# A precise float32 attention and MLP kernel: value products in two passes with high and low values side by side

## Chip, cores and metric

One core of a Trainium2 chip. The metric is the device time of one execution in microseconds; the median of three runs stands for the kernel.

## The reference

Two attention layers over the same context: 8 batches, 1024 tokens each, width 512, 16 heads of 32, and 64 context rows per batch.

```python
# layer 0
q = x @ Wq + bq;  k = inp @ Wk + bk;  v = inp @ Wv + bv
attn = softmax(q k^T / sqrt(32));  x = x + (attn v) @ Wo + bo
x = x + gelu(x @ W1 + b1) @ W2 + b2          # 512 -> 2048 -> 512
# layer 1: relu on q, k, v; causal mask; out = attn v + x; layer norm
```

## The kernel before, in words

**Precision.** Each float32 operand of a product is split into a high part in TensorE's rounded format (fp32r) and a low part, the rest. A product is then three passes: high by high, high by low, low by high. ScalarE mostly makes the high part (a copy), VectorE or GpSimd the low one (a subtraction).

**Tiling.** Tokens go in 16 tiles of 512. Activations lie transposed, with the features on the partitions in four chunks c of 128, so a chunk holds four heads. A full product of one chunk is 12 matmuls of 128x128 by 128x512.

**Stages.** The opening makes keys and values of both layers, stores them in DRAM (high and low), and takes tile 0 through attention. Then comes `over_periods` (L49). In a period of the first phase attention of tile `a` is interleaved by hand with the first half of the MLP of tile `m` = `a` - 1; there are 15 such periods, then one with the MLP alone. The second phase does the MLP's second half and the attention of layer 1 in the same manner. Each engine has a `body(second, a, m)` that writes out its own order, and semaphores tie them together; every queue runs in order.

**One period of the first phase on TensorE** (`body`, L1236), with `f` for `first` (MLP up, L1085), `t` for `then` (MLP down, L1107), `q` for `queries`, `s` for `score`, `T` for `turn` (eight transposes of the probabilities, L1187), `v` for `values` and `p` for `project`:

```
f0 f1 q0 f2 q1 f3 s0 t0 s1 q2 t1 T0 s2 q3 t2 T1 s3 t3 f4 v0 f5 v1 T2 f6 T3 f7 v2 v3 t4 p0 p1 t5 p2 p3 t6 t7
```

**The value product** (TensorE `values`, L1190; matmul L1204). Chunk c holds two pairs of heads, e = 0 and 1. The stationary tile `v_hl[:, part, c, e]` has the 64 context rows of two heads on the 128 partitions and their values in 64 of its 128 columns; the other 64 are zero. Six matmuls (two e, three passes) add up in one bank of PSUM, `acc[:, c % 2]`, so chunks alternate between two banks:

```python
for part, x in ((0, pT_hi), (0, pT_lo), (1, pT_hi)):
    mm = pe.matmul(acc[:, c % 2], v_hl[:, part, c, e], x[:, c % 2, e], ...)
```

It waits for the low probabilities of chunk c (`pT_lo_made`) and, from the third chunk on, for `v_done` n - 1, that is until the bank was read two chunks before. ScalarE copies the result to `xo_hi` (`values`, L548, copy L552), and VectorE makes `xo_lo` from it (`values`, L833, subtraction L844), one instruction each. `project` (L1208) then multiplies with `Wo`; its first chunk waits for `v_done` of all four, and VectorE adds the result to the residual (`add_attention`, L846).

**What stands around it.** `gelu` (ScalarE, L566) is two instructions, L572 and L578; `low_hidden` (VectorE, L759, L764) makes the low part from them, with both inputs in SBUF. `shift` is the maximum and the subtraction of a softmax (VectorE, L800, L802), `exps` the exponential (ScalarE, L538), `invert` the sum and reciprocal (VectorE, L811, L823), `normalise` the product with it (GpSimd, L382), `high_probs` and `low_probs` the split of the transposed probabilities (ScalarE L546, VectorE L830). `add_mlp` is VectorE's addition of an MLP result. The opening (L1307 on TensorE) has the same steps with key and value products (`kv_group`) between them; it splits the first half of `w1` on VectorE (L894) just ahead of its third `values`.

**SP** issues all loads and stores. `load_v` (L217) fills `v_hl` by 8 DMAs per batch of two tiles. At the last tile of the first phase it fetches the values of layer 1, then waits for the last projection (`w_ready`) and fetches the second half of `w1` (L229) and of `w2`.

Of the kernel before, what the change touches and what calls it, by code (L numbers as in the profile page):

```python
# [6 lines left out]
F32 = mybir.dt.float32  # L7
F32R = mybir.dt.float32r
# [13 lines left out]
S = 64  # L22
# [51 lines left out]
def build_layers(nc, io, persist, scratch):  # L74
# [31 lines left out]
    pT_lo = at("pT_lo", [P, 2, 2, N], F32R, base + 72 * KB)  # L106
    k_hl = at("k_hl", [P, 2, C, HC * S], F32R, base + 80 * KB)
    v_hl = at("v_hl", [P, 2, C, 2, P], F32R, base + 88 * KB)
    g_hi = at("g_hi", [P, 4, N], F32R, base + 96 * KB)
    g_lo = at("g_lo", [P, 4, N], F32R, base + 104 * KB)  # L110
    g_full = at("g_full", [P, 2, N], F32, base + 112 * KB)
# [30 lines left out]
    with ExitStack() as ctx:  # L142
# [38 lines left out]
        probs_ready, t_ready = sem("probs_ready"), sem("t_ready")  # L181
        pT_hi_made, pT_lo_made = sem("pT_hi_made"), sem("pT_lo_made")
        v_ready, v_done, o_hi_made = sem("v_ready"), sem("v_done"), sem("o_hi_made")
        w_ready, x1_made = sem("w_ready"), sem("x1_made")
        h_hi_made, h_lo_made = sem("h_hi_made"), sem("h_lo_made")
        f_ready, gelu_made, g_hi_made, g_lo_made = sem("f_ready"), sem("gelu_made"), sem("g_hi_made"), sem("g_lo_made")
# [19 lines left out]
        def _(sp):  # L206
# [9 lines left out]

            def load_v(layer, b):  # L217
                src = scratch["v"][layer].rearrange("l (b s) (c e g d) -> b e g s l c d", s=S, e=2, g=2, d=HD)[b]
                for e in range(2):
# [85 lines left out]
            def body(second, a, m):  # L305
                if not second:
# [7 lines left out]
                    if a is not None:  # L314
                        if not a.fixed or a.n >= 2:
                            sp.wait_ge(y_stored[a.u], 16 * a.half)
                        sp.dma_start(x_res[:, a.u], x0_dram[:, :, columns(a.n)]).then_inc(res_loaded[a.u], 16)
                        following = next_keys(second, a)
                        if following is not None:
                            sp.wait_ge(v_ready, 4 * a.n + 4)  # L320
                            load_v(*following)
                        if a.fixed and a.n == NT - 1:
                            sp.wait_ge(w_ready, 4 * NT)
                            load_w1(1)
                            for j in range(JH):
                                sp.dma_start(w2b_raw[:, j], io["w2"][(JH + j) * P:(JH + j + 1) * P, :]).then_inc(w2_loaded, 16)
                            sp.dma_start(wq1_raw[:], io["wq1"].rearrange("(c p) n -> p c n", p=P)).then_inc(late_loaded, 16)
# [38 lines left out]
        def _(pool):  # L366
# [5 lines left out]
            pool.memset(v_hl[:].bitcast(F32), 0.0).then_inc(kv_zeroed, 1)  # L372

            def split_x(n):
                for c in range(C):
# [48 lines left out]
            def body(second, a, m):  # L424
                if not second:
                    if a is not None:
                        for c in range(C):
                            normalise(a, c)
                        for c in range(C):
                            low_hidden_in(a, c)  # L430
                        if not (a.fixed and a.n == NT - 1):
# [72 lines left out]
        def _(act):  # L504
# [97 lines left out]
            def body(second, a, m):  # L602
# [20 lines left out]
                exps(a, 2)  # L623
                queries(second, a, 3)
                high_probs(a, 1)
                exps(a, 3)
                gelu(second, m, 4)
                if not second:
                    values(a, 0)
                gelu(second, m, 5)  # L630
                if not second:
                    values(a, 1)
                high_probs(a, 2)
                gelu(second, m, 6)
                high_probs(a, 3)
                gelu(second, m, 7)
                if not second:
                    if a is None:
# [6 lines left out]
                    values(a, 2)  # L645
                    values(a, 3)
                    for c in range(C):
                        hidden_in(a, c)
# [102 lines left out]
        def _(dve):  # L751
# [93 lines left out]

            def add_attention(a, c):  # L846
                if a is None:
# [48 lines left out]
            def body(second, a, m):  # L896
# [28 lines left out]
                add_mlp(second, m, 2)  # L925
                low_probs(a, 1)
                shift(second, a, 3)
                add_mlp(second, m, 3)
# [4 lines left out]
                values(second, a, 0)  # L933
                low_hidden(m, 5)
                values(second, a, 1)
                low_probs(a, 2)
                low_hidden(m, 6)
                low_probs(a, 3)
                low_hidden(m, 7)
                if not second:  # L940
                    values(second, a, 2)
                    values(second, a, 3)
                    add_mlp(second, m, 4)
                    add_attention(a, 0)
                    add_attention(a, 1)
                    add_mlp(second, m, 5)
# [116 lines left out]
        def _(pe):  # L1063
# [126 lines left out]
            def values(second, a, c):  # L1190
# [3 lines left out]
                pe.wait_ge(pT_lo_made, 2 * n + 2)  # L1194
                if c == 0 and a.u == 0:
                    pe.wait_ge(v_loaded, 128 * a.half + 128)
                if c < 2:
                    pe.wait_ge(q_read, n + 3)
                else:
# [36 lines left out]
            def body(second, a, m):  # L1236
# [16 lines left out]
                then(second, m, 2)  # L1253
                turn(second, a, 1)
                score(second, a, 3)
                then(second, m, 3)
                first(second, m, 4)
                values(second, a, 0)
# [4 lines left out]
                turn(second, a, 3)  # L1263
                first(second, m, 7)
                values(second, a, 2)
                if not second:
                    values(second, a, 3)
                    then(second, m, 4)
                    project(a, 0)
                    project(a, 1)  # L1270
                    then(second, m, 5)
                    project(a, 2)
                    project(a, 3)
                    then(second, m, 6)
                    then(second, m, 7)
                    return
                then(second, m, 4)
                values(second, a, 3)
                then(second, m, 5)
# [145 lines left out]
```

## Time and profile before

| | |
|---|---|
| median of 3 runs | 2640.06 us (2639.04 to 2645.56) |
| profiled execution | 2639.67 us |
| its span, first to last instruction | 2637.9 us |
| mean granted TensorE clock | 0.989 of full |
| chain of work that ended last | TensorE 82%, VectorE 5%, issue 4%, GpSimd 3%, ScalarE 3% |

In the profile PE is TensorE, DVE VectorE, ACT ScalarE, POOL GpSimd and SPq the DMA-issuing queue of SP. Times are microseconds from the start of the span. Matmuls are pipelined: a row shows 0.39 us for one while the next starts 0.227 us after it, so the step from start to start is what one costs. In a row of the timeline the square bracket holds the idle time ahead of it and what ended that. A row with x2 stands for two instructions in one stretch. In the rows of windows the columns are the stretch, its length, the busy time of PE, its weight loads, DVE, ACT and POOL with the number of instructions, the granted clock of TensorE (1.00 is 2.4 GHz, 0.50 is 1.2), and the share and rate of DMA.

### The profile page before, as it was taken

What the parts mean: (1) busy time and instruction counts of PE and PEld (TensorE: products, weight loads), DVE (VectorE), ACT (ScalarE), POOL (GpSimd) and SP (SyncE); (2) the same over time, 40 slices, a digit from 0 to 9 for tenths busy, and PEclk for the clock granted to TensorE, in tenths of its full rate; (3) what the DMA queues carried; (4) which work ended last, traced back from release to release, by engine and by line L of the source; (5) the groups of instructions that cost most, each with busy time, mean ns of one, the idle gap of its engine ahead of it and who ended that gap; (6) DMA issues with size and microseconds to landing.
All of it is one profiled execution on the core that took longest, in us unless ns stands there. A gap on an engine that the chain in (4) does not pass through costs nothing.

```text
span 2637.9 us, 33931 instructions
## 1 busy us (share of the span) xinstructions
PE 2546.4 (97%) x12488; PEld 2132.3 (81%) x12488; DVE 1359.1 (52%) x1923; ACT 1078.7 (41%) x1571; POOL 872.4 (33%) x601
## 2 busy tenths in 40 slices
PE   7899999999999999999999999999999999999995
PEld 5688888888888888888888888888888888888874
DVE  3565444554445554455532656555556555555564
ACT  3444333343333433333433444444444444444433
POOL 4412212122222122221212344543444445444445
PEclk8899999999999999999999999999999999999998
DMA  5422221122220222211242121111212111121200
GB/s 201 153 88 80 81 88 39 50 80 85 84 76 14 80 85 84 81 33 55 69 164 88 48 68 44 46 52 64 72 64 72 48 50 53 48 72 64 72 17 32
DMA packets 149706, 187.32 MB, mean 71 GB/s; under 512 B 56929, under 2 KB 65377, under 8 KB 149602
## 3 DMA queue, kind: packets, MB, share of 16 engines
q1 hardware_dynamic: 149602, 185.78, 21.9%
q8 instruction: 83, 1.36, 0.2%
q14 instruction: 21, 0.17, 0.0%
HBM read 110.25 MB, written 75.50 MB: 70 GB/s over the span
## 4 chain that ended last, share of the span: by engine, by line
PE 82%; DVE 5%; issue 4%; POOL 3%; ACT 3%; DMA 1%; SPq 1%; POOLq 0%; DVEq 0%; ACTq 0%
PE mlp L1085 27%; PE mlp L1107 20%; PE acc L1132 11%; PE acc L1220 7%; PE acc L1204 6%; PE turned L1187 3%; PE scores L1169 2%; DVE probs L802 2%; DVE row_max L800 2%; PE scores L1173 2%; PE scores L1171 2%; POOL q_lo L391 1%; PE scores L1165 1%; PE acc L1233 1%; POOL probs L382 1%
## 5 line engine op out<-in xcount | busy, mean ns | idle before, releaser
L764 DVE TENSOR_TENSOR g_lo<-g_full,g_hi 128x512 fp32r<-128x512 f32 x256 | 209.2, 817 | 564.6 <-ACT g_hi L578 564.5
L382 POOL TENSOR_TENSOR probs<-probs,row_inv 128x1024 f32<-128x1024 f32 x128 | 244.5, 1910 | 641.4 <-DVE row_inv L823 539.6
L572 ACT ACTIVATE g_full<-mlp,bias 128x512 f32<-128x512 f32 x256 | 176.3, 689 | 422.9 <-PE mlp L1085 422.8
L538 ACT ACTIVATE probs<-probs 128x1024 f32<-128x1024 f32 x128 | 135.5, 1058 | 334.5 <-DVE probs L802 334.5
L778 DVE TENSOR_TENSOR x_res<-mlp,x_res 128x512 f32<-128x512 f32 x192 | 132.3, 689 | 255.1 <-PE mlp L1107 254.6
L387 POOL TENSOR_TENSOR h_lo<-x_res,h_hi 128x512 fp32r<-128x512 f32 x64 | 82.5, 1289 | 425.0 <-ACT h_hi L564 425.0
L395 POOL TENSOR_TENSOR xo_lo<-x_res,xo_hi 128x512 fp32r<-128x512 f32 x64 | 82.7, 1292 | 389.0 <-ACT xo_hi L586 389.0
L1132 PE MATMUL acc<-xo_hi,wq_hi 128*128 128x512 f32 x512 | 202.3, 395 | 2.9 <-POOL xo_lo L395 2.9
L1085 PE MATMUL mlp<-h_hi,w1b_hi 128*128 128x512 f32 x512 | 203.5, 398 | 0.0
L1107 PE MATMUL mlp<-g_hi,w2b_hi 128*128 128x512 f32 x512 | 202.4, 395 | 0.3
L1132 PE MATMUL acc<-xo_lo,wq_hi 128*128 128x512 f32 x512 | 202.1, 395 | 0.0
L1085 PE MATMUL mlp<-h_hi,w1a_hi 128*128 128x512 f32 x512 | 202.0, 394 | 0.0
L1132 PE MATMUL acc<-xo_hi,wq_lo 128*128 128x512 f32 x512 | 201.0, 392 | 0.0
L1107 PE MATMUL mlp<-g_hi,w2a_hi 128*128 128x512 f32 x512 | 199.8, 390 | 0.3
L1107 PE MATMUL mlp<-g_hi,w2b_lo 128*128 128x512 f32 x512 | 199.9, 390 | 0.0
L1107 PE MATMUL mlp<-g_lo,w2b_hi 128*128 128x512 f32 x512 | 199.8, 390 | 0.0
L1085 PE MATMUL mlp<-h_hi,w1b_lo 128*128 128x512 f32 x512 | 199.7, 390 | 0.0
L1107 PE MATMUL mlp<-g_lo,w2a_hi 128*128 128x512 f32 x512 | 199.6, 390 | 0.0
L1107 PE MATMUL mlp<-g_hi,w2a_lo 128*128 128x512 f32 x512 | 199.5, 390 | 0.0
L1085 PE MATMUL mlp<-h_hi,w1a_lo 128*128 128x512 f32 x512 | 199.5, 390 | 0.0
L1085 PE MATMUL mlp<-h_lo,w1b_hi 128*128 128x512 f32 x512 | 199.4, 389 | 0.0
L1085 PE MATMUL mlp<-h_lo,w1a_hi 128*128 128x512 f32 x512 | 199.4, 389 | 0.0
(137 smaller groups left out, 5922.5 us busy)
## 6 DMA issues: line engine op xcount, KB each, us to landing
x_in<-in_xT SPq DMA_DIRECT2D x16, 1024.0 KB, 7.1
x_res<-in_xT SPq DMA_DIRECT2D x16, 1024.0 KB, 12.8
x_hi_scratch<-h_hi SPq DMA_DIRECT2D x16, 1024.0 KB, 9.7
x_lo_scratch<-h_lo SPq DMA_DIRECT2D x16, 1024.0 KB, 11.6
y_scratch<-x_res SPq DMA_DIRECT2D x16, 1024.0 KB, 4.7
h_hi<-x_hi_scratch SPq DMA_DIRECT2D x16, 1024.0 KB, 5.8
h_lo<-x_lo_scratch SPq DMA_DIRECT2D x16, 1024.0 KB, 8.4
x_res<-y_scratch SPq DMA_DIRECT2D x16, 1024.0 KB, 5.5
```

The lines of the kernel that those rows point to most:

```text
L382: pool.tensor_tensor(p3, p3, row_inv[:, c % 2].unsqueeze(2).to_broadcast([P, HEADS, S]), ALU.mult).then_inc(probs_ready, 1)
L387: pool.tensor_tensor(h_lo[:, c], x_res[:, a.u, c], h_hi[:, c], ALU.subtract).then_inc(h_lo_made, 1)
L395: pool.tensor_tensor(xo_lo[:, c], x_res[:, m.u, c], xo_hi[:, c], ALU.subtract).then_inc(x2_lo_made, 1)
L538: act.activation(probs[:, c % 2], probs[:, c % 2], ACT.Exp, scale=SCALE).then_inc(exp_made, 1)
L572: act.activation(g_full[:, j % 2], mlp[:, j % 2], ACT.Gelu_apprx_tanh, bias=b1[:, JH * second + j:JH * second + j + 1]).then_inc(gelu_made, 1)
L764: dve.tensor_tensor(g_lo[:, j % 4], g_full[:, j % 2], g_hi[:, j % 4], ALU.subtract).then_inc(g_lo_made, 1)
L778: dve.tensor_tensor(x, mlp[:, g % 2], x, ALU.add).then_inc(y_made, 1)
L1085: mm = pe.matmul(mlp[:, j % 2], w[:, j, c], x[:, c], start=(i == 0), stop=(i == 11))
L1107: mm = pe.matmul(mlp[:, g % 2], w[:, j, c * P:(c + 1) * P], x[:, jj], start=(i == 0), stop=(i == 11))
L1132: mm = pe.matmul(acc[:, c % 2], w[:, k, c * P:(c + 1) * P], x[:, k], start=(i == 0), stop=(i == 11))
L1204: mm = pe.matmul(acc[:, c % 2], v_hl[:, part, c, e], x[:, c % 2, e], start=(i == 0), stop=(i == 5))
L1220: mm = pe.matmul(acc[:, c % 2], w[:, k, c * P:(c + 1) * P], x[:, k], start=(i == 0), stop=(i == 11))
```

## The change

In the first phase the stationary tile carries the high values in the 64 columns that were used and the low values in the 64 that were zero. Two passes (high and low probabilities) then give high and low products in one go, the low ones on the other 64 partitions; the product of low by low comes along. Each e has its own bank, so a chunk takes both banks of `acc`. ScalarE copies each half (64 partitions); VectorE subtracts and then adds the other half from the other partitions, for each e. TensorE waits for `v_done` of the chunk before (`v_done` n), and for the first chunk for the fourth `q_read`. The `values` steps move on all three engines, and on TensorE the order of `then` 4 and 5 and the projections; the opening's order stays. Layer 1 keeps its three passes and `v_hl`; GpSimd fills that tile with zeros again at the switch, ahead of its loads.

```diff
 # SP: load_v, layer 0
+ col = (2 * (part ^ e) + g) * HD
+ sp.dma_start(v_cols[g * S:(g + 1) * S, :, e, col:col + HD], src[e, g][:, part])   # 8 of them
 # SP: body, at the switch
  sp.wait_ge(v_ready, 4 * a.n + 4)
+ if a.fixed and a.n == NT - 1:
+     sp.wait_ge(v_rezeroed, 1)
  load_v(*following)
 # POOL: body, last tile, after low_hidden_in
+ pool.wait_ge(v_ready, 4 * NT)
+ pool.memset(v_hl[:].bitcast(F32), 0.0).then_inc(v_rezeroed, 1)
 # ACT: values
- act.activation(xo_hi[:, c], acc[:, c % 2], ACT.Copy).then_inc(o_hi_made, 1)
+ for e in range(2):
+     rows = slice(64 * e, 64 * e + 64)
+     act.activation(xo_hi[rows, c], acc[rows, e], ACT.Copy).then_inc(o_hi_made, 1)
 # DVE: values, layer 0
- dve.wait_ge(o_hi_made, 4 * a.n + c + 1)
- dve.tensor_tensor(xo_lo[:, c], acc[:, c % 2], xo_hi[:, c], ALU.subtract).then_inc(v_done, 1)
+ for e in range(2):
+     rows, other = slice(64 * e, 64 * e + 64), slice(64 - 64 * e, 128 - 64 * e)
+     count = 8 * a.n + 2 * c + e + 1
+     low = xo_lo[rows, c].bitcast(F32)
+     dve.wait_ge(o_hi_made, count)
+     dve.tensor_tensor(xo_lo[rows, c], acc[rows, e], xo_hi[rows, c], ALU.subtract).then_inc(o_step, 1)
+     dve.wait_ge(o_step, count)
+     mm = dve.tensor_tensor(xo_lo[rows, c], acc[other, e], low, ALU.add)
+ mm.then_inc(v_done, 1)
 # PE: values, layer 0
+ if c == 0:
+     pe.wait_ge(q_read, n + 4)
+ else:
+     pe.wait_ge(v_done, n)
+ for e in range(2):
+     pe.matmul(acc[:, e], v_cols[:, c, e], pT_hi[:, c % 2, e], start=True, stop=False)
+     mm = pe.matmul(acc[:, e], v_cols[:, c, e], pT_lo[:, c % 2, e], start=False, stop=True)
+ mm.then_inc(v_ready, 1)
```

The orders from the last score on, before (-) and after (+), in the first phase:

```diff
 # TensorE
-s3 t3 f4 v0 f5 v1 T2 f6 T3 f7 v2 v3 t4 p0 p1 t5 p2 p3 t6 t7
+s3 v0 t3 f4 v1 T2 f5 v2 T3 f6 f7 v3 t4 t5 p0 p1 p2 p3 t6 t7
 # ScalarE (high_probs, exps, gelu, values)
-hp1 exp3 g4 v0 g5 v1 hp2 g6 hp3 g7 v2 v3
+hp1 v0 exp3 g4 v1 hp2 g5 v2 hp3 g6 g7 v3
 # VectorE (low_probs, shift, add_mlp, invert, low_hidden, values, add_attention)
-lp1 sh3 am3 inv3 lh4 v0 lh5 v1 lp2 lh6 lp3 lh7 v2 v3 am4 aa0 aa1 am5 aa2 aa3 am6 am7
+lp1 sh3 v0 am3 inv3 lh4 v1 lp2 lh5 v2 lp3 lh6 lh7 v3 am4 am5 aa0 aa1 aa2 aa3 am6 am7
```

## Rows read from the trace of the kernel before

**Rows 1.** The page, part 1: busy time and share of the span of each engine
```profile
PE 2546.4 (97%) x12488; PEld 2132.3 (81%) x12488; DVE 1359.1 (52%) x1923; ACT 1078.7 (41%) x1571; POOL 872.4 (33%) x601
```

**Rows 2.** Busy time of each engine in one period of the first phase
```profile
371.00:451.67 80.67, 80.21 (x392) 67.30 (x392) 39.92 (x52) 31.07 (x46) 17.60 (x12) 1.00 0.20 66
```

**Rows 3.** Timeline of PE, that period (start, length, engine, line, operation)
```profile
409.05 0.40 PE L1107 MATMUL mlp<-g_hi,w2a_hi 128*128 128x512 f32 x1
...
414.51 0.39 PE L1204 MATMUL acc<-pT_hi,v_hl 128*128 128x512 f32 x1
...
415.87 0.39 PE L1085 MATMUL mlp<-h_hi,w1a_hi 128*128 128x512 f32 x1
...
419.96 1.04 PE L1187 MATMUL turned<-ident,probs 128*128 128x128 f32 x8
420.76 0.48 PE L1085 MATMUL mlp<-h_hi,w1a_hi 128*128 128x512 f32 x1
```

**Rows 4.** Timeline of DVE, the same stretch
```profile
410.85 1.23 DVE L802 TENSOR_TENSOR probs<-scores,row_max 128x1024 f32<-128x1024 f32 x1
412.00 0.75 DVE L780 SCALAR_TENSOR_TENSOR x_res<-mlp,bias,x_res 128x512 f32<-128x512 f32 x1
413.20 1.22 DVE L811 TENSOR_REDUCE row_sum<-probs 128x16 f32<-128x1024 f32 x1 [0.46 <-ACT probs L538]
414.45 0.25 DVE L823 RECIPROCAL row_inv<-row_sum 128x16 f32<-128x16 f32 x1
416.10 1.14 DVE L764 TENSOR_TENSOR g_lo<-g_full,g_hi 128x512 fp32r<-128x512 f32 x1 [1.39 <-ACT g_hi L578]
417.16 0.68 DVE L844 TENSOR_TENSOR xo_lo<-acc,xo_hi 128x512 fp32r<-128x512 f32 x1
...
421.40 1.28 DVE L830 TENSOR_TENSOR pT_lo<-turned,pT_hi 128x512 fp32r<-128x512 f32 x2
```

**Rows 5.** Timeline of POOL, the same stretch
```profile
414.79 1.91 POOL L382 TENSOR_TENSOR probs<-probs,row_inv 128x1024 f32<-128x1024 f32 x1 [4.89 <-DVE row_inv L823]
```

**Rows 6.** Timeline of all engines, second phase, where POOL leads DVE by 0.16 us
```profile
1510.55 1.30 POOL L402 TENSOR_TENSOR x_sum<-x_res 128x512 f32<-128x512 f32 x1
...
1510.71 1.68 DVE L764 TENSOR_TENSOR g_lo<-g_full,g_hi 128x512 fp32r<-128x512 f32 x1 [1.35 <-ACT g_hi L578]
```

**Rows 7.** Timeline of PE and DVE in the opening
```profile
87.29 0.39 PE L1204 MATMUL acc<-pT_hi,v_hl 128*128 128x512 f32 x1
...
92.69 0.63 DVE L844 TENSOR_TENSOR xo_lo<-acc,xo_hi 128x512 fp32r<-128x512 f32 x1
...
103.12 5.55 DVE L894 TENSOR_TENSOR w1a_lo<-w1a_raw,w1a_hi 128x2048 fp32r<-128x2048 f32 x2
108.59 1.27 DVE L844 TENSOR_TENSOR xo_lo<-acc,xo_hi 128x512 fp32r<-128x512 f32 x2
...
110.01 0.77 PE L1220 MATMUL acc<-xo_hi,wo_hi 128*128 128x512 f32 x1 [5.27 <-DVE xo_lo L844]
```

**Rows 8.** Gaps of PE near the end of the run, and TensorE's clock by the microsecond
```profile
2568.88 0.77 PE L1132 MATMUL acc<-xo_hi,wq_hi 128*128 128x512 f32 x1 [2.88 <-POOL xo_lo L395]
...
2582.86 0.51 PE L1165 MATMUL scores<-neg_r,ones_r 128*128 128x512 f32 x1 [2.58 <-DVE probs L802]
...
2568.00:2569.00 1.00, 0.12 (x1) 0.15 (x1) 0.72 (x6) 0.00 (x0) 1.00 (x2) 0.59 0.00 0
2575.00:2576.00 1.00, 1.00 (x6) 0.81 (x5) 0.00 (x0) 0.97 (x3) 0.20 (x1) 0.99 0.00 0
2583.00:2584.00 1.00, 1.00 (x8) 0.95 (x9) 0.06 (x1) 0.91 (x1) 1.00 (x1) 1.00 0.00 0
```

**Rows 9.** Timeline at the switch of layers: SP's loads of w1, ACT's split of it
```profile
1335.95 5.33 SPq L229 DMA_DIRECT2D w1b_raw<-in_w  x8
...
1353.54 3.70 ACT L518 ACTIVATE w1b_hi<-w1b_raw 128x2048 fp32r<-128x2048 f32 x2
```

More of the change, by code:

```diff
@@ L108, in build_layers @@
     v_hl = at("v_hl", [P, 2, C, 2, P], F32R, base + 88 * KB)
+    v_cols = at("v_cols", [P, C, 2, P], F32R, base + 88 * KB)
     g_hi = at("g_hi", [P, 4, N], F32R, base + 96 * KB)
@@ L218, in load_v @@
                 src = scratch["v"][layer].rearrange("l (b s) (c e g d) -> b e g s l c d", s=S, e=2, g=2, d=HD)[b]
+                if layer == 0:
+                    for e in range(2):
+                        for g in range(2):
+                            for part in range(2):
+                                col = (2 * (part ^ e) + g) * HD
+                                sp.dma_start(v_cols[g * S:(g + 1) * S, :, e, col:col + HD].bitcast(F32),
+                                             src[e, g][:, part]).then_inc(v_loaded, 16)
+                    return
                 for e in range(2):
@@ L371, in _ @@
             pool.memset(k_hl[:].bitcast(F32), 0.0)
-            pool.memset(v_hl[:].bitcast(F32), 0.0).then_inc(kv_zeroed, 1)
+            pool.memset(v_cols[:].bitcast(F32), 0.0).then_inc(kv_zeroed, 1)
             def split_x(n):
@@ L430, in body @@
                             low_hidden_in(a, c)
+                        if a.fixed and a.n == NT - 1:
+                            pool.wait_ge(v_ready, 4 * NT)
+                            pool.memset(v_hl[:].bitcast(F32), 0.0).then_inc(v_rezeroed, 1)
                         if not (a.fixed and a.n == NT - 1):
@@ L625, in body @@
                 high_probs(a, 1)
+                if not second:
+                    values(a, 0)
                 exps(a, 3)
@@ L628, in body @@
                 if not second:
-                    values(a, 0)
+                    values(a, 1)
+                    high_probs(a, 2)
                 gelu(second, m, 5)
                 if not second:
-                    values(a, 1)
-                high_probs(a, 2)
-                gelu(second, m, 6)
+                    values(a, 2)
+                else:
+                    high_probs(a, 2)
+                    gelu(second, m, 6)
                 high_probs(a, 3)
+                if not second:
+                    gelu(second, m, 6)
                 gelu(second, m, 7)
@@ L644, in body @@
                         split_high(wq1[0], wq1_raw, 1, wq1_hi_made)
-                    values(a, 2)
                     values(a, 3)
@@ L927, in body @@
                 shift(second, a, 3)
+                if not second:
+                    values(second, a, 0)
                 add_mlp(second, m, 3)
@@ L932, in body @@
                 low_hidden(m, 4)
-                values(second, a, 0)
-                low_hidden(m, 5)
+                if second:
+                    values(second, a, 0)
+                    low_hidden(m, 5)
                 values(second, a, 1)
                 low_probs(a, 2)
-                low_hidden(m, 6)
+                if not second:
+                    low_hidden(m, 5)
+                    values(second, a, 2)
+                else:
+                    low_hidden(m, 6)
                 low_probs(a, 3)
+                if not second:
+                    low_hidden(m, 6)
                 low_hidden(m, 7)
                 if not second:
-                    values(second, a, 2)
                     values(second, a, 3)
                     add_mlp(second, m, 4)
+                    add_mlp(second, m, 5)
                     add_attention(a, 0)
                     add_attention(a, 1)
-                    add_mlp(second, m, 5)
                     add_attention(a, 2)
@@ L1196, in values @@
                     pe.wait_ge(v_loaded, 128 * a.half + 128)
+                if not second:
+                    if c == 0:
+                        pe.wait_ge(q_read, n + 4)
+                    else:
+                        pe.wait_ge(v_done, n)
+                    for e in range(2):
+                        pe.matmul(acc[:, e], v_cols[:, c, e], pT_hi[:, c % 2, e], start=True, stop=False)
+                        mm = pe.matmul(acc[:, e], v_cols[:, c, e], pT_lo[:, c % 2, e], start=False, stop=True)
+                    mm.then_inc(v_ready, 1)
+                    return
                 if c < 2:
@@ L1255, in body @@
                 score(second, a, 3)
+                if not second:
+                    values(second, a, 0)
+                    then(second, m, 3)
+                    first(second, m, 4)
+                    values(second, a, 1)
+                    turn(second, a, 2)
+                    first(second, m, 5)
+                    values(second, a, 2)
+                    turn(second, a, 3)
+                    first(second, m, 6)
+                    first(second, m, 7)
+                    values(second, a, 3)
+                    then(second, m, 4)
+                    then(second, m, 5)
+                    for c in range(C):
+                        project(a, c)
+                    then(second, m, 6)
+                    then(second, m, 7)
+                    return
                 then(second, m, 3)
@@ L1265, in body @@
                 values(second, a, 2)
[L1266 to L1276, printed above, removed]
                 then(second, m, 4)
```

1 line of the change is left out of this document (added).

## Prediction

> **What bounds the kernel now.** I read the page first: TensorE is busy for 97% of the span and no other engine for much over half [rows 1]. Then one period of the first phase (one body of the loop, 80.85 us apart, 15 of them): TensorE is busy for all but half a microsecond of it and VectorE for half of it [rows 2]. So a matmul taken away in that phase is time gained, provided that nothing new makes TensorE wait; and any new wait is lost in full, because TensorE has no later idle time in which to catch up. Then I walked through the middle of one period, in order of time, on each engine. The reader is to see there how short the work is on TensorE that stands between one `values` step and the next, and how long the chain on ScalarE and VectorE is that has to fit behind it.
>
> **What is removed.** Six value matmuls take 415.87 - 414.51 = 1.36 us, so 0.227 each [rows 3]. Each `values` call loses two: 0.45 us, four calls a tile make 1.81 us, and 16 tiles 29.0 us. That is all that the change can bring; 15 of the tiles lie in the periods, the first in the opening.
>
> **What is added.** A value tile now fills both banks of `acc`, so `values(c+1)` can't start until VectorE has finished reading tile c (the wait on `v_done` n). VectorE does four instructions where it did one, in two dependent pairs. The trace has none on 64 partitions. The nearest row is the same subtraction on 128, 0.68 us [rows 4]; bounds are the full price and half of it, and I take the full one, since each partition still streams 512 elements. A dependent step starts 0.03 us after the end of the one before (413.20 + 1.22 to 414.45), an independent one 0.07 ahead of that end (410.85 + 1.22 to 412.00) [rows 4]. One `values` step is then 0.72 + 0.61 + 0.72 + 0.61, about 2.67 us from start to start, in place of 0.61. ScalarE's second copy (0.5 us) lies beside this.
>
> **The walk, in the times of that period.** All is unchanged until the last score ends at 409.05 [rows 3].
> - TensorE: values 0 to 409.97, then `then` 3 and `first` 4, 2.72 us each, to 415.41.
> - VectorE: the last shift's subtraction ends at 412.07 [rows 4]; values 0 from 412.01 to 414.76. TensorE wants this for values 1 at 415.41: no wait. Then the addition of `then` 3 (0.75) and `invert` 3 (1.22 + 0.03 + 0.25), to 416.84. GpSimd's product starts 0.09 later, as before (414.70 to 414.79) [rows 4, 5]: 416.93 to 418.84.
> - ScalarE: behind `first` 4 come its gelu and the copy, and the low half is due on VectorE 1.59 after the end of `first` 4 (414.51 to 416.10) [rows 3, 4]: at 417.00.
> - Here two things collide. This low half reads two tiles in SBUF while GpSimd works. At 416.10 it took 1.14 us and ended 0.54 after GpSimd's product [rows 4, 5], one of 15 such pairs. With GpSimd only 0.16 us ahead it took 1.68 us and ended 0.54 after GpSimd's end again [rows 6]. So at 417.00, 0.07 behind GpSimd, it would end at 418.84 + 0.54 = 419.38.
> - VectorE: values 1 from 419.31, then both `low_probs` of chunk 2 (1.28) [rows 4] end at 423.26. TensorE resumes 0.14 later (a rate seen at the end of the opening's long wait: 108.59 + 1.27 to 110.01) [rows 7]: 423.40.
> - TensorE in the meantime: values 1 (0.91), the turn (0.80) and `first` 5 (2.81; turn and first matmul as at 419.96 and 420.76) [rows 3] reach 419.93, where values 2 should start.
>
> **The new wait is 3.5 us a period.** Behind it in TensorE's queue stands the rest of the period, none of which can go ahead. After it, values 2 to `first` 7 give the other engines 7 us, and values 3 finds its inputs ready. Last, `then` 4 and 5 (5.4 us) hide the four VectorE steps of values 3, with some 1 us to spare. The four projections in a row cost nothing: a bank is read in 0.75 us behind a 2.72 us neighbour. Net per period: 3.47 - 1.81 = +1.66 us; times 15 = **+25 us**.
>
> **The opening** keeps its order and had two banks to run ahead with. Values 1 began at 87.29, before VectorE read values 0 at 92.69 [rows 7]. Now it starts at 92.69 + 2.67 + 0.14 = 95.5, and turn 2, the low probabilities, the next turn and the low half of `w1` (103.12 before) follow some 4 us late. Then values 2 is read (108.59 before) in 2.7 us, values 3 starts only after that, takes 0.9 + 0.2 + 0.6, and is read in another 2.7; before, both took 1.27. The projections, at 110.01 before [rows 7], start 4 + 2.7 + 1.8 + 2.7 - 1.3 = 10 us later. Bounds 7 (if half of the first delay is hidden) and 13 (if the slower clock of such waits is paid here too). I take **+10**.
>
> **The clock.** A wait can also lower TensorE's clock. After a solid stretch, 2.88 us of idle sufficed at the end of the run: clock 0.59 in that microsecond, half (1.2 GHz) after it and back at 2.4 by 2575, some 6 us of which half is lost, 3 us. After 2.58 us of idle it stayed at full [rows 8]. Mine is 3.5 by starts, 3.3 as the trace counts idle, longer than both, but between full blocks of matmuls. Between 0 and 3 us for each period I take 1 (half of them at 2): **+15**, bounds 0 and 46.
>
> **At nothing:** the first fill with zeros is half as long and off the path. At the switch of layers the queue of SP now waits for GpSimd's four low halves and a new memset before its 8 loads of v; those loads, 5.2 us, and the memset move `w1`'s second half, issued from 1335.95, by about 10 us. ScalarE wants it at 1353.54 and TensorE only 50 us after the issue [rows 9]; without that cover it would cost up to 2 us, once. The other 64 loads of v in the first phase keep their number and size.
>
> **Sum.** 2639.67 (the profiled execution; the median is 2640.06, so it stands for it) + 10 + 25 + 15 = 2689.7, forecast **2690 us**, chance 0.50. Without the loss of clock this case gives 2675, with it everywhere 2721.
>
> **Rivals.**
> *VectorE comes first in the race.* GpSimd's lead at 417 is only 0.07 us by my walk. If anything holds it back (a dependent step that costs 0.05 more, four times), the low half goes first at 0.69 us. Then values 1 ends at 420.3, the low probabilities at 421.57, and values 2 starts at 421.71: a wait of 1.78 for 1.81 saved. The total is 2640 + 10 = **2650**, chance 0.35. For it: the small margin. Against: the second phase, where 0.16 was enough for GpSimd [rows 6]. The Trainium skill, SBUF — State Buffer, section "SBUF: two separate sides", says of the pair of ports shared by these engines that whichever "starts first gets the pair for the whole instruction". By that rule a change of sign in the lead moves the sum from 2690 to 2650, nothing in between; the trace agrees for GpSimd first [rows 4 to 6], and no row shows the other order with this product.
>
> *The half-height steps are cheap.* If one on 64 partitions took half of 0.68 us, values 0 would be over at 413.4, GpSimd at 417.5, and the low half at 418.0. Values 1 and the low probabilities would end by 420.6, the wait would be 0.8 and each period gain 1.0: -15, and the opening +7, so some **2630**, faster. It decides at a step of about 0.5 us. Chance 0.07: no row has a half-height step. The Trainium skill, VectorE: DVE Perf Modes, section on the TRN2 errata, gives (N + 151)/0.96 ns for an fp32 `tensor_tensor` with N the free size alone, 691 ns at 512; by that the step keeps its full price and this case falls. The subtraction of 128 partitions agrees with it at 0.68 to 0.69 [rows 4].
>
> *The wait is longer still*, with the clock lost each time and the opening at 13: above 2715, chance 0.08. That the matmuls are not really saved can't be: the two passes are written out.
>
> **How the numbers follow.** About 0.3% (8 us) is what a measurement of this kernel tells from no change. The range 2645 to 2718 takes in the forecast's case with its clock terms from 0 to nearly all, and most of the second; below lie the cheap steps and a fringe. The forecast's own range is 2672 to 2718. Faster by over 0.3%: 0.06 (most of the cheap case). Within it: 0.14, the lower part of the second case, 2640 to 2648, and little else. Slower: 0.80.
>
> **What would show it.** Right: 128 fewer matmuls; in each period of the first phase one idle gap of TensorE before the third `values`, put down to `pT_lo`, near 3.3 us; a low half there of about 2.4 us with GpSimd just ahead; half clock after some gaps; a projection in the opening that starts near 120. Wrong: a gap under 2 us with the low half at 0.69 (second case); VectorE steps on 64 partitions of 0.35 us; a wait before values 1 or before the projections in the steady periods, which I take to be covered by 0.6 and 1 us.

## The result, and the profile after

The changed kernel takes **2655.85 us** (median of 5 runs, 2655.34 to 2656.22), against 2640.06 (of five as well): ratio 1.0056, 95% interval 1.0042 to 1.0071. It is slower, as forecast, but by 16 us and not by 50. The profiled execution took 2656.16 us; its span is 2654.4, 16.5 over the span before.

The page, part 1 (busy time and share of the span of each engine):

```profile
PE 2523.7 (95%) x12360; PEld 2107.9 (79%) x12360; DVE 1484.2 (56%) x2115; ACT 1116.4 (42%) x1635; POOL 880.2 (33%) x602
```

TensorE has 128 matmuls less and is busy for 22.7 us less than in [rows 1], and its share of the chain that ended last falls from 82% to 75%, while VectorE's rises from 5% to 11%. The matmuls are saved; the time went into waits. The waits of TensorE (line, releaser, us in total, times, longest):

```profile
PE acc L1240 <- DVE pT_lo L852: 25.5, 15, 1.7
...
PE acc L1240 <- DVE xo_lo L872: 15.8, 2, 8.2
...
PE acc L1267 <- DVE xo_lo L872: 3.6, 1, 3.6
...
PE mlp L1122 <- DVE x_res L800: 2.4, 2, 1.3
```

The 15 waits for `pT_lo` are one in each period of the first phase, ahead of the third `values`. One period, from the second score to that of the next, to be laid beside [rows 2]:

```profile
402.52:483.54 81.02, 78.88 (x384) 65.95 (x385) 47.76 (x65) 33.40 (x51) 18.24 (x12) 1.00 0.19 65
```

It lasts 81.02 us where it lasted 80.85, and TensorE is idle for 2.1 us of it (1.68 before the third `values`, 0.46 before the second score, which was there before). Its timeline in the middle of that period:

```profile
425.98 0.39 PE L1240 MATMUL acc<-pT_hi,v_cols 128*128 128x512 f32 x1
...
426.89 1.04 PE L1224 MATMUL turned<-ident,probs 128*128 128x128 f32 x8
...
432.38 0.50 PE L1240 MATMUL acc<-pT_hi,v_cols 128*128 128x512 f32 x1 [1.68 <-DVE pT_lo L852]
```

Values 1 start at 425.98, turn 2 at 426.89; `first` 5 behind it would end near 430.5, and values 2 start at 432.38, 1.9 us late by starts, 1.68 as the trace counts idle. The clock stays at full. VectorE in the same stretch [rows 4 is its counterpart]:

```profile
421.41 1.22 DVE L824 TENSOR_TENSOR probs<-scores,row_max 128x1024 f32<-128x1024 f32 x1
422.55 0.68 DVE L870 TENSOR_TENSOR xo_lo<-acc,xo_hi 64x512 fp32r<-64x512 f32 x1
423.26 0.69 DVE L872 TENSOR_TENSOR xo_lo<-acc,xo_lo 64x512 fp32r<-64x512 f32 x1
423.96 0.69 DVE L870 TENSOR_TENSOR xo_lo<-acc,xo_hi 64x512 fp32r<-64x512 f32 x1
424.69 0.69 DVE L872 TENSOR_TENSOR xo_lo<-acc,xo_lo 64x512 fp32r<-64x512 f32 x1
425.41 0.75 DVE L802 SCALAR_TENSOR_TENSOR x_res<-mlp,bias,x_res 128x512 f32<-128x512 f32 x1
...
427.32 0.25 DVE L845 RECIPROCAL row_inv<-row_sum 128x16 f32<-128x16 f32 x1
427.56 0.69 DVE L786 TENSOR_TENSOR g_lo<-g_full,g_hi 128x512 fp32r<-128x512 f32 x1
428.17 0.68 DVE L870 TENSOR_TENSOR xo_lo<-acc,xo_hi 64x512 fp32r<-64x512 f32 x1
...
431.04 1.29 DVE L852 TENSOR_TENSOR pT_lo<-turned,pT_hi 128x512 fp32r<-128x512 f32 x2
```

And GpSimd:

```profile
427.65 2.37 POOL L394 TENSOR_TENSOR probs<-probs,row_inv 128x1024 f32<-128x1024 f32 x1 [7.19 <-DVE row_inv L845]
```

The reader is to see two things. First, the four steps of values 0 run from 422.55 to 425.38, and the addition behind them starts at 425.41: a chunk costs 2.86 us from start to start, not the 2.67 of the forecast. Only the first of them starts ahead of the end of the step before it. The two dependent starts come 0.03 and 0.04 us behind an end, as forecast; the two independent ones, forecast 0.07 ahead of an end, come 0.01 and 0.03 behind it, and that is the difference. Second, it is as large as the margin of the race: the low half of the gelu (427.56) now starts 0.09 *ahead* of GpSimd's product (427.65), takes its plain 0.69 us, and it is GpSimd that is slowed, to 2.37.

In 12 of the 15 periods the lead is 0.08 or 0.09 us. In the first, the second and the last both start within 0.01 us of each other. The low half kept its 0.69 us there too, but no sum could have told so:

```profile
265.50 2.46 POOL L394 TENSOR_TENSOR probs<-probs,row_inv 128x1024 f32<-128x1024 f32 x1 [7.19 <-DVE row_inv L845]
265.50 0.69 DVE L786 TENSOR_TENSOR g_lo<-g_full,g_hi 128x512 fp32r<-128x512 f32 x1
```

The opening, on VectorE and on TensorE [rows 7]:

```profile
92.59 0.62 DVE L870 TENSOR_TENSOR xo_lo<-acc,xo_hi 64x512 fp32r<-64x512 f32 x1
...
107.14 4.48 DVE L923 TENSOR_TENSOR w1a_lo<-w1a_raw,w1a_hi 128x2048 fp32r<-128x2048 f32 x2
111.54 0.67 DVE L870 TENSOR_TENSOR xo_lo<-acc,xo_hi 64x512 fp32r<-64x512 f32 x1
...
117.22 0.68 DVE L870 TENSOR_TENSOR xo_lo<-acc,xo_hi 64x512 fp32r<-64x512 f32 x1 [2.85 <-ACT xo_hi L569]
```

```profile
95.51 0.77 PE L1240 MATMUL acc<-pT_hi,v_cols 128*128 128x512 f32 x1 [8.18 <-DVE xo_lo L872]
...
114.51 0.77 PE L1240 MATMUL acc<-pT_hi,v_cols 128*128 128x512 f32 x1 [7.58 <-DVE xo_lo L872]
...
120.20 0.76 PE L1267 MATMUL acc<-xo_hi,wo_hi 128*128 128x512 f32 x1 [3.64 <-DVE xo_lo L872]
```

Values 1 start at 95.51 (forecast 95.5), the projections at 120.20, 10.2 us later than before (forecast 10). Between the two, errors of about 1 us cancel. The split of `w1` begins 4.0 us late as forecast, but takes 4.48 us in place of 5.55. From the start of values 3 (114.51) to their first reading (117.22) it is 2.7 us and not 1.8, with TensorE's clock at half (granted 0.50 from 115 to 117). The rest is mostly the longer chunk, twice.

The account of the span: opening 10.1 (the second scores of the first period start at 159.51, at 149.46 before), 15 periods 2.3, and in the second phase, whose code is unchanged, two short waits, 1.6 us each with their slower restart. This is one of them, then the loads of instructions that the trace shows around each of the two (DMA queue, number of loads, MB, share of the 16 DMA engines; 1891 to 1900, and 2196 to 2204):

```profile
1897.37 0.49 PE L1122 MATMUL mlp<-h_hi,w1b_hi 128*128 128x512 f32 x1 [1.07 <-DVE x_res L800]
```

```profile
q8 instruction: 3, 0.05, 2.9%
```

```profile
q8 instruction: 3, 0.05, 3.2%
```

Both waits are for the first matmul of an iteration of the second phase's loop on TensorE, the third and the fifth of six. VectorE's addition, which the row names, is not what they are for: `first` 0 waits for an earlier one (over by 1893.4), and the loads of its operands, issued by 1882, take 8.6 us. In these two iterations instructions are loaded again in this queue, in the second, fourth and sixth none are, and in the kernel before none from 1810 to 2490. In all 14 traces of this case it is the same: each of these waits (23 in 11 kernels) ends 4.3 to 4.9 us behind the start of a pair of such loads, and the three kernels without the wait (before, experiments 1 and 3) have no such pair there. That the wait is for the code is thus shown by what goes together, not by an edit. Why some kernels load their loop again and others do not is open.

The last 0.8 us come at the end of the run. Together 16.4 of 16.5.

### The profile page after: what moved, and what is told of

Its sections match the earlier page's. It is cut to its first block, busy times and chain, and to the rows that moved or that the text cites. A ratio compares the mean times of both kernels' runs of the same rounds, so it can differ in the third digit from the quotient of the medians.

```text
span 2654.4 us, 33933 instructions
## 1 busy us (share of the span) xinstructions
PE 2523.7 (95%) x12360; PEld 2107.9 (79%) x12360; DVE 1484.2 (56%) x2115; ACT 1116.4 (42%) x1635; POOL 880.2 (33%) x602
## 4 chain that ended last, share of the span: by engine, by line
PE 75%; DVE 11%; issue 5%; ACT 3%; POOL 3%; DMA 1%; SPq 1%; POOLq 0%; DVEq 0%; ACTq 0%
PE mlp L1122 24%; PE mlp L1144 19%; PE acc L1169 11%; PE acc L1267 7%; PE acc L1251 3%; PE turned L1224 2%; DVE probs L824 2%; DVE row_max L822 2%; PE scores L1206 2%; PE scores L1210 1%; PE scores L1208 1%; DVE pT_lo L852 1%; POOL q_lo L403 1%; DVE xo_lo L870 1%; PE scores L1202 1%
## 5 line engine op out<-in xcount | busy, mean ns | idle before, releaser
L394 POOL TENSOR_TENSOR probs<-probs,row_inv 128x1024 f32<-128x1024 f32 x128 | 251.3, 1963 | 676.7 <-DVE row_inv L845 573.8
L786 DVE TENSOR_TENSOR g_lo<-g_full,g_hi 128x512 fp32r<-128x512 f32 x256 | 202.2, 790 | 484.3 <-ACT g_hi L595 484.0
```

Source lines behind the costliest of these rows:

```text
L394: pool.tensor_tensor(p3, p3, row_inv[:, c % 2].unsqueeze(2).to_broadcast([P, HEADS, S]), ALU.mult).then_inc(probs_ready, 1)
L786: dve.tensor_tensor(g_lo[:, j % 4], g_full[:, j % 2], g_hi[:, j % 4], ALU.subtract).then_inc(g_lo_made, 1)
```

## The experiments

Each was timed beside the kernel before, on the same chip, and ratios are to that kernel. The chip was one for experiments 1 to 4, another for 5 to 8, and the first again for 9 and 10. Of the last two, on a third, one execution each stands.

**1. `invert` 3 ahead of the addition: who comes first at the low half.**

```diff
 # DVE body, first phase
  values(second, a, 0)
- add_mlp(second, m, 3)
  invert(second, a, 3)
+ add_mlp(second, m, 3)
```

> The changed kernel with one swap on VectorE: in the first phase invert 3 stands ahead of the addition of then 3, so GpSimd's product starts some 0.7 us earlier, ahead of the low half of the gelu. Theory (the two engines exclude each other while this low half runs, and the order of their starts made the difference between the forecast and the measured time): the low half, due at the same time, takes about 1.8 us in place of 0.69, the values step behind it starts 1.1 to 1.2 us later, TensorE's wait before the third values goes from 1.7 to 2.9 us as the trace counts it, 15 times, +17 us: about 2673 us, and up to 2719 if the clock falls after each such wait (2.83 and 2.88 us were enough elsewhere). Rival (the lock is not what matters, the DVE chain is as long anyway): low half 0.69 us, wait 1.7, 2656 us.

Measured 2698.37 us, ratio 1.0232 (1.0215 to 1.0249). VectorE, GpSimd and TensorE in one period, then TensorE's clock (columns as in [rows 2]) behind the first of these waits and at 443:

```profile
434.38 1.88 DVE L786 TENSOR_TENSOR g_lo<-g_full,g_hi 128x512 fp32r<-128x512 f32 x1
```

```profile
433.81 1.91 POOL L394 TENSOR_TENSOR probs<-probs,row_inv 128x1024 f32<-128x1024 f32 x1 [6.54 <-DVE row_inv L845]
```

```profile
440.38 0.50 PE L1243 MATMUL acc<-pT_hi,v_cols 128*128 128x512 f32 x1 [2.90 <-DVE pT_lo L852]
```

```profile
191.83:194.83 3.00, 3.00 (x19) 2.58 (x18) 2.07 (x3) 2.27 (x4) 0.00 (x0) 1.00 0.00 0
443.00:444.00 1.00, 1.00 (x4) 0.81 (x4) 0.99 (x2) 0.94 (x2) 0.00 (x0) 0.50 0.00 0
```

GpSimd leads by 0.57 us (0.56 to 0.66 over the periods), the low half takes 1.88 us and ends 0.54 after GpSimd's end, and the wait is 2.81 to 2.91 us in all 15 periods, 43.2 us in total against 25.5. The theory holds: who starts first at the low half sets the wait. The rest is the clock: behind 14 of the 15 waits TensorE ran for a while at half (1.2 GHz), not behind the first. The span grew by 41.5 us, of which 17.7 are wait; as the two short waits of the second phase (3.2 us) are absent here, some 27 us are lost clock, 1.8 for each of the 15 waits. So this is the branch that I had forecast for the change itself. Its time lies 8 us over the 2690, but its parts differ: the waits are shorter than the 3.3 us of the forecast, and the loss of clock is 27 us and not 15.

**2. Without VectorE's additions** (the low-value products are computed but not added).

```diff
- dve.tensor_tensor(xo_lo[rows, c], acc[rows, e], xo_hi[rows, c], ALU.subtract).then_inc(o_step, 1)
- dve.wait_ge(o_step, count)
- mm = dve.tensor_tensor(xo_lo[rows, c], acc[other, e], low, ALU.add)
+ mm = dve.tensor_tensor(xo_lo[rows, c], acc[rows, e], xo_hi[rows, c], ALU.subtract)
```

> The changed kernel without VectorE's two additions of the low-value products (that part of the product is left out). Theory (VectorE's chain values 1 and low probabilities 2 sets the third values): the values step falls from 2.86 to 1.2 us; GpSimd's product then comes some 1.6 us earlier and ahead of the low half, which gets 0.9 us longer, so the wait falls from 1.87 to about 0.5 by starts, and the opening's delay from 10 to about 5 us: 2655.9 - 20 - 5 = about 2630 us. Rival (each of the four steps costs little, the wait is that for both banks to be copied by ScalarE): the wait stays near 1.7 us and the time near 2650.

Measured 2635.42 us, ratio 0.9986 (0.9977 to 0.9996). The wait is 0.57 to 0.7 us, the projections of the opening start at 115.4. VectorE at the low half of a period:

```profile
419.29 1.09 DVE L786 TENSOR_TENSOR g_lo<-g_full,g_hi 128x512 fp32r<-128x512 f32 x1 [1.45 <-ACT g_hi L595]
420.30 1.38 DVE L869 TENSOR_TENSOR xo_lo<-acc,xo_hi 64x512 fp32r<-64x512 f32 x2
421.71 1.29 DVE L852 TENSOR_TENSOR pT_lo<-turned,pT_hi 128x512 fp32r<-128x512 f32 x2
```

The chain on VectorE is the bound, as the theory says, but the time came out 5 us above its 2630: two steps take 1.41 us, not 1.2, which makes 3 of the 5. And again the low half, 1.4 us behind GpSimd's start, is slowed (1.09).

**3. The new order alone**, with the arithmetic of before: its three `body` functions with the orders of the change.

> The kernel before (three passes, two alternating banks, one step on VectorE) with only the new order of all three engines in the first phase. Theory (the new order by itself costs nothing and brings nothing, the loss is in the exchange of one bank for two and one step for four): 2640 us within 3, no wait of TensorE before any values. Rival (part of the loss is the order: four projections in a row, values spread out): 2643 or more with a wait in each period.

Measured 2638.91 us, ratio 1.000 (0.9991 to 1.001), with no wait before any `values`. The order costs nothing by itself, and the four projections in a row do not either.

**4. The new arithmetic alone**, in the old order of all three engines.

> The changed kernel with the old order of all three engines in the first phase (two passes, both banks, four steps). Theory (each values must wait until VectorE has done 2.9 us on the one before): waits before the second (about 2 us) and the fourth values (3.8), before turn 3 (about 1) and before the projections (about 1.2), together some 8 us against 1.8 saved: +93 us over the kernel before, and 10 from the opening, 2745 us, up to 2775 if the waits of nearly 4 us also lower the clock. Rival (the order does not matter much, other work covers): under 2680.

Measured 2772.18 us, ratio 1.051 (1.0492 to 1.0527). Its waits (columns as above):

```profile
PE acc L1227 <- DVE xo_lo L867: 104.7, 32, 8.2
...
PE turned L1211 <- DVE pT_lo L847: 10.0, 15, 0.7
```

The new order is what keeps the change from costing 5%. The waits before the second (1.8) and fourth `values` (4.1) are near what was expected, the one before turn 3 is a bit shorter (0.7), and the one expected before the projections (1.2) did not come in any period. So it is 6.6 us a period and not 8. That the time is still at the upper end of what was expected is the clock (0.973 in the mean).

**5 to 7. What holds the third `values`: the banks or the queue?** Experiment 5 has only the order of chunk 2's probabilities changed, 6 only the banks, 7 both.

```diff
 # 5 and 7, on ACT (DVE likewise, low_probs before values)
- values(a, 1)
  high_probs(a, 2)
+ values(a, 1)
 # 6 and 7: odd chunks into the scores' banks
+ def value_bank(rows, c, e):
+     if c % 2 == 0:
+         return acc[rows, e]
+     return scores[rows, 2 * e:2 * e + 2].rearrange("p b n -> p (b n)")
 # PE values
- else: pe.wait_ge(v_done, n)
+ elif c == 1: pe.wait_ge(shifted, n + 3)
+ else: pe.wait_ge(v_done, n - 1)
```

> The changed kernel with one swap on ScalarE and VectorE: high and low probabilities of chunk 2 stand ahead of values 1. The third values needs both. Theory (VectorE has to do both between the low half of the gelu and the third values, in whichever order, 1.2 + 2.9 us): the same wait of 1.7 us, now put down to xo_lo (v_done) in place of pT_lo, 2656 us within 3. Rival (only the low probabilities' place in the queue is at fault): the wait falls under 0.3 us and the time to about 2630.

Measured 2656.27 us, ratio 1.007 (1.0053 to 1.0087). The wait is as long and has another name (15 times in the periods, 2 in the opening):

```profile
PE acc L1242 <- DVE xo_lo L872: 41.1, 17, 8.2
```

> The changed kernel with odd value chunks in the two banks of the scores, which are free between the last shift and the next tile's scores, so a values step waits only for the reading of the chunk two before; orders as in the change. Theory (low probabilities 2 stand behind values 1 in VectorE's queue): the wait before the third values stays 1.7 us in each period, and only the opening gets shorter, by 2 to 4 us of its 10: 2652 us. Rival (the lack of a second pair of banks by itself makes the wait): 2625.

Measured 2655.41 us, ratio 1.0063 (1.0046 to 1.008). The periods are as expected. The opening was a miss: it gains 0.6 us, not 2 to 4. Its waits only move:

```profile
PE acc L1248 <- DVE pT_lo L857: 25.7, 15, 1.7
...
PE acc L1275 <- DVE xo_lo L877: 10.6, 1, 10.6
...
PE turned L1229 <- DVE pT_lo L857: 7.2, 1, 7.2
```

The projections start at 119.57, behind VectorE's chain of eight steps, whatever the banks. 

> Both together: odd chunks in the scores' banks, and the probabilities of chunk 2 ahead of values 1. Theory: now neither values 1 nor the queue holds the third values; the low probabilities end at about 1.2 us after the low half of the gelu, before TensorE needs them, no wait in the periods, each gains the whole 1.8 us: 15 times 1.8 = 27 us under the kernel before, plus the opening's delay of 6 to 9: 2619 to 2622 us. Rival (four VectorE steps a chunk overload VectorE, so a wait comes up elsewhere, before the fourth values or the projections): over 2635.

Measured **2622.73 us**, ratio 0.9938 (0.9922 to 0.9955), just above the 2619 to 2622 of the theory. No wait before any `values` is left in the periods, and one period is

```profile
397.16:476.20 79.04, 78.58 (x385) 66.05 (x385) 47.60 (x65) 33.26 (x51) 18.23 (x12) 1.00 0.20 67
```

1.81 us under the 80.85 of before. Neither half of this edit is worth anything measurable; both together bring 33 us against experiments 5 and 6. The rule of two conditions is plain here: the third `values` waits for the later of two things that one engine does one after the other.

**8. The same, with the opening reordered as well**: chunk 2's probabilities ahead of values 1 there, and values 2 and 3 ahead of the split of `w1`'s first half.

> The same, and in the opening the probabilities of chunk 2 ahead of values 1, and values 2 and 3 ahead of the split of the first half of w1 on ScalarE and VectorE. Theory (the opening's delay is VectorE's chain behind the split): the projections there start near 112 in place of 120, the delay falls to about 2 to 4 us: 2614 to 2618 us. Rival (the split comes too late for the first MLP product or stalls the projections): no better than without it.

Measured **2617.68 us**, ratio 0.9917 (0.9901 to 0.9934): faster than both kernels. The opening still has a wait of 6.8 us before the projections and one of 4.3 before a turn, and its projections start at 113.51 (expected 112), 3.5 us later than before the change.

**9. Both subtractions first, then both additions.**

```diff
  for e in range(2):
      dve.tensor_tensor(... subtract).then_inc(o_step, 1)
+ for e in range(2):
      dve.wait_ge(o_step, 8 * a.n + 2 * c + e + 1)
      mm = dve.tensor_tensor(... add)
```

> The changed kernel with VectorE's four steps of a chunk in another order: both subtractions, then both additions, so no step waits for the one just before it. Theory (a dependent pair costs the overlap of two starts, and the race at the low half is what decides): the step falls from 2.86 to about 2.5 us, so GpSimd's product starts some 0.3 to 0.4 us earlier, now ahead of the low half, which grows to about 2.1 us; the faster VectorE makes the kernel slower: the wait before the third values goes from 1.7 to about 2.8 us, +17 us and a loss of clock as in the swap of invert and addition, 2673 to 2698 us. Rival (shorter steps simply shorten the wait): 2656 - 15 * 0.38, and 1 in the opening, 2649 us.

Measured 2660.42 us, ratio 1.0076 (1.006 to 1.0092). Neither theory nor rival came about, since both took the four steps to get shorter. They do not:

```profile
423.25 1.40 DVE L868 TENSOR_TENSOR xo_lo<-acc,xo_hi 64x512 fp32r<-64x512 f32 x2
424.68 1.39 DVE L873 TENSOR_TENSOR xo_lo<-acc,xo_lo 64x512 fp32r<-64x512 f32 x2
426.10 0.75 DVE L802 SCALAR_TENSOR_TENSOR x_res<-mlp,bias,x_res 128x512 f32<-128x512 f32 x1
```

Two steps take 1.40 us and four 2.85, though none depends on the one just before. So a dependent pair is not what costs the overlap. In two of the 15 periods, though, the race went the other way, in the second and the last, which in the change itself are two of the three with both starts within 0.01 us. VectorE, GpSimd and TensorE in the second:

```profile
264.49 2.44 DVE L786 TENSOR_TENSOR g_lo<-g_full,g_hi 128x512 fp32r<-128x512 f32 x1
```

```profile
264.48 1.91 POOL L394 TENSOR_TENSOR probs<-probs,row_inv 128x1024 f32<-128x1024 f32 x1 [7.18 <-DVE row_inv L845]
```

```profile
271.05 0.50 PE L1241 MATMUL acc<-pT_hi,v_cols 128*128 128x512 f32 x1 [3.46 <-DVE pT_lo L852]
```

GpSimd started 0.01 us ahead, the low half took 2.44 us in place of 0.69, and the wait was 3.46 in place of 1.70. The last period is its like: 0.01 us, 2.44 us and a wait of 3.45 that ends at 1326.00. These two are what the forecast had for every period (a low half of 2.4 us, a wait of 3.3). TensorE's clock behind the first and behind the second of them:

```profile
273.00:274.00 1.00, 1.00 (x7) 0.83 (x6) 0.97 (x2) 0.97 (x2) 0.00 (x0) 1.00 0.00 0
...
1328.00:1329.00 1.00, 1.00 (x5) 0.90 (x4) 0.97 (x2) 0.97 (x3) 0.00 (x0) 0.50 0.06 16
```

It stayed at full behind one and fell to half behind the other, so the length of a wait alone does not tell what the clock does.

**10. The same edit on the best version.**

> The best version so far (odd chunks in the scores' banks, probabilities of chunk 2 ahead, opening reordered) with the same order of VectorE's steps. Theory (here the third values waits for the low probabilities of chunk 2 only, which come straight behind the low half of the gelu): the low half again gets about 1.4 us longer, its low probabilities end at most 0.1 us before or after TensorE needs them, so the periods stay as they are or lose up to 0.5 us each, and the opening gains 1 us: 2616 to 2624 us. Rival (a shorter chain is a gain everywhere): 2613 to 2616.

Measured 2620.23 us, ratio 0.9921 (0.9908 to 0.9935), not to be told from experiment 8. As the steps are no shorter, it tests neither theory nor rival.

**11 and 12. Why the half steps do not overlap.** Two subtractions of 256 columns without additions (the rest of the low part is left out), once on partitions 0 to 63 and once on all 128. One execution of each stands.

```diff
+ rows, cols = slice(0, 64), slice(256 * e, 256 * e + 256)      # 128 in experiment 12
+ mm = dve.tensor_tensor(xo_lo[rows, c, cols], acc[rows, e, cols], xo_hi[rows, c, cols], ALU.subtract)
```

> The kernel without the additions, with VectorE's two subtractions of a chunk both on partitions 0 to 63, each on 256 of the 512 columns (the rest of the low part is left out). It measures how two short steps follow each other. Theory A (a step on half the partitions lets nothing start before its end): the second starts at or after the end of the first, as with the halves of the change. Theory B (it is the move from partitions 0 to 63 to 64 to 127 that costs the overlap): the second starts 0.07 us ahead of the end of the first. About 2630 us in both.

> The same on all 128 partitions, 256 columns each (the addition is left out here too, and columns get the product of one bank only). Theory A and B both: the second step starts 0.07 us ahead of the end of the first, as the full steps of the kernel before do. If it does not, the shorter row and not the height is what costs the overlap. About 2630 us.

Measured 2624.23 and 2623.76 us (about 2630 expected). On 64 partitions:

```profile
418.32 0.75 DVE L870 TENSOR_TENSOR xo_lo<-acc,xo_hi 64x256 fp32r<-64x256 f32 x2 [0.41 <-ACT xo_hi L569]
418.99 1.27 DVE L852 TENSOR_TENSOR pT_lo<-turned,pT_hi 128x512 fp32r<-128x512 f32 x2
```

Two steps of 0.41 us in 0.75, and the next starts 0.08 before their end; on 128 partitions it is the same to 0.01. So theory A falls. What is left is theory B: in the change each step has an input or its output start at another partition (0 or 64) than in the step before. It is left by elimination: no run has a step of 64 partitions and all 512 columns behind one on the same partitions. The Trainium skill, VectorE: DVE Perf Modes, section "Two Vector instructions with no wait between them", says that an instruction whose input or output starts in another quadrant (32 partitions) than the last one in that memory starts only when every earlier one has finished. By that rule the first step of a chunk is free and the three others and the instruction behind them are held; the trace agrees at each of the five (422.55 is 0.08 ahead of an end; 423.96, 424.69 and 425.41 are 0.01 to 0.04 behind one; so is 423.26, and it and 424.69 are dependent as well). It agrees in experiment 9 too, where none of the four is dependent on the one just before and three are still held, and in 11 and 12, where by the rule neither step is.

## Why the prediction was right or wrong

- *What is removed*: right. 128 matmuls, and experiment 7 returns it: without waits the periods lose the 1.8 us each (80.85 to 79.04).
- *What is added*: four steps at the full price, 0.69 us each on 64 partitions, was right. **The step that failed** is "an independent one 0.07 ahead of that end", the two terms of 0.61 in 0.72 + 0.61 + 0.72 + 0.61. It was read from steps that all start at partition 0 (there it holds; the row says 0.08). In the change the independent steps start 0.01 to 0.03 us behind an end, as their operands start at another partition, so these terms are 0.70 and 0.72 and a chunk is 2.86 and not 2.67 us. The rule of the Trainium skill's VectorE: DVE Perf Modes that stands with experiments 11 and 12 says so, and I did not use it.
- *The walk*: it put GpSimd's product 0.07 us ahead of the low half. With the longer chunk on VectorE it is 0.09 behind (0.08 to 0.09 in 12 periods, under 0.01 in three). A small error in a term thus turned a branch: the low half 0.69 in place of 2.4 us, the wait 1.9 in place of 3.5. The mechanism of the branch was right: experiment 1 brings it about in every period, and two periods of experiment 9 have sizes near the forecast's (a low half of 2.44 us, waits of 3.46 and 3.45). This was the rival "VectorE comes first in the race", with its cause (a dependent step that costs 0.05 more, four times: the size was right, the reason wrong), its wait of 1.78 (measured 1.9) and its 2650 (measured 2656). I should have given it the greater chance, or seen that a margin of 0.07 is less than the error of a sum of so many terms. Even the branch that came was held by 0.09 us and less.
- *The net of a period*: +1.66 forecast, +0.17 measured in the loop, so +2.3 us in all 15 where 25 were forecast.
- *The opening*: +10 forecast, 10.1 measured. The delay of values 1 and its cause are right; that the sum is so close is in part luck, as the split of `w1` was 1.1 us shorter than taken and the slower clock, which I had left to the upper bound, cost 0.9.
- *The clock*: +15 forecast, none measured in the periods, since the waits of 1.7 us did not lower it in any of the 15. The term belonged to the branch that did not come. There (experiment 1) it is 27 us, so I had sized it low; of the two waits of 3.5 us in experiment 9 it followed one.
- *At nothing*: no wait of TensorE at the switch of layers, and none before the projections or values 1 in the periods: right. At the switch the cover was used: ScalarE waited 3.1 us there for `w1`, TensorE did not.
- *Not foreseen*: the two short waits in the second phase, 3.2 us. They go with a second load of the loop's instructions, in this kernel as in every other that has them, and neither before nor in experiments 1 and 3 is there one. What brings that load about is open; nothing here was made to find it.
- The half-height rival was refuted: 0.69 us each.

## What to carry to other kernels

When TensorE is the bound, price a saved pass against the time until its output can be read, and give the longer reading a second pair of banks and the wanted operand its place in front of it: here one alone brought nothing, both brought 33 us. Where two sums of many terms decide who comes first, take the margin for zero and price both branches; a swap that looks harmless (experiment 1) cost 43 us. Steps of VectorE that alternate between partition halves lost the overlap with their neighbours, about 0.1 us at each independent start. An edit can also cost time in code that it does not touch: look for loads of instructions beside a wait whose named cause had long been done.

## What the runs showed of the hardware

- A VectorE low half with two inputs in SBUF that starts 0.01 us behind a GpSimd product ends 0.54 us after that product (2.44 us in place of 0.69); 0.09 us ahead of it, it runs at its own price and GpSimd takes 2.37 in place of 1.91.
- 2.8 to 2.9 us of idle between full blocks lowered TensorE's clock to half behind 14 of 15 waits (experiment 1) and cost 1.8 us for each of the 15 on average; 1.7 us left it at full in all 15 periods of the change; of two waits of 3.5 us (experiment 9) one left it at full and one did not.
- A VectorE step on 64 partitions of 512 columns takes the 0.69 us of one on 128. Such steps that alternate between partitions 0 and 64 follow each other at 0.70 to 0.73 us; full ones at 0.60 to 0.62.
- In the second phase's loop the first matmul of an iteration started 1.0 to 1.7 us behind the one before it, in place of 0.23, wherever a pair of instruction loads had begun 4.3 to 4.9 us earlier (23 times in 11 kernels), and nowhere else.
